# Four gated triangle layers: gate product out of PSUM on VectorE, centre and scale on GpSimd; layer 1 blocks stored channel by channel, masked two rows at once

## What was changed

1. `output` of layers 0 and 1. Before, ScalarE wrote the transposed chunk with its gain and bias from PSUM to a tile wt in SBUF, VectorE multiplied odd chunks by the gate and GpSimd even ones, VectorE scaled every chunk, and GpSimd centred it. Now ScalarE writes gain and bias back into the same PSUM bank, VectorE multiplies every chunk by the gate from there, and GpSimd both centres and scales. TensorE's next transpose into a bank waits for the gate product.
2. Layer 1's blocks. Stage, left and right are laid out channel outside, row position inside (16 bf16 values in a run), as in the other layers, not row position outside. The copy packed_left is gone: TensorE reads its moving operand from the loaded block. The ring of packed grows from 2 to 4.
3. GpSimd masks both rows of a chunk of layer 1 in one instruction (128x1024), which writes pairs of neighbouring row positions. Layer 0 keeps one row at a time.
4. `project` of layers 0 and 1. The f16 part hi is a second product of zs and R (R in PSUM) and comes first; before, it was a cast of xn. Layer 3 keeps the cast.

```diff
@@ -436,7 +436,7 @@
         r_terms = sb("r_terms", [P, 2, CH], BF16)
         xn, hi, lo = sb("xn", [P, 2, CH]), sb("hi", [P, 8, CH], F16), sb("lo", [P, 8, CH], F16)
         sig, gates = sb("sig", [P, 4, CH]), sb("gates", [P, 4, CH])
-        by_row = low == BF16
+        paired = low == BF16
         stage = sb("stage", [P, 2, 2, 2, 2, C // HG, SEG * HG], low)
         Z, VAR, R, GATE = ps[0][:, 0, :], ps[0][0:2 * BATCH, 1, :], ps[1][:, 0, :], ps[1][:, 1, :]
         PAIR = [ps[2], ps[3]]
...
@@ -456,8 +456,6 @@
         def staged(b, q, row):
 
             at = q % SCH * ROWS + row
-            if by_row:
-                return stage[:, b].rearrange("p g b l n (i h) -> p (g b) (l n) i h", h=HG)[:, :, :, at, :]
             return stage[:, b].rearrange("p g b l n (h i) -> p (g b) (l n) h i", h=HG)[:, :, :, :, at]
 
         def bodies_of(eng, step):
...
@@ -689,10 +687,14 @@
                 m = i * BODY + q
                 dve.wait_ge(c["spread_done"].sem, c["spread_done"](m + 1))
                 dve.wait_ge(c["lo_done"].sem, c["lo_done"](m - 1))
+                if masked:
+                    dve.wait_ge(c["gate_mm_done"].sem, c["gate_mm_done"](m - 7))
+                    dve.tensor_tensor(hi[:, q % 8, :], zs[:, q % 16, :], R, ALU.mult).then_inc(c["hi_done"].sem, 1)
                 dve.tensor_tensor(xn[:, q % 2, :], zs[:, q % 16, :], R, ALU.mult).then_inc(c["xn_done"].sem, 1)
                 dve.wait_ge(c["xn_done"].sem, c["xn_done"](m + 1))
-                dve.wait_ge(c["gate_mm_done"].sem, c["gate_mm_done"](m - 7))
-                dve.tensor_copy(hi[:, q % 8, :], xn[:, q % 2, :]).then_inc(c["hi_done"].sem, 1)
+                if not masked:
+                    dve.wait_ge(c["gate_mm_done"].sem, c["gate_mm_done"](m - 7))
+                    dve.tensor_copy(hi[:, q % 8, :], xn[:, q % 2, :]).then_inc(c["hi_done"].sem, 1)
                 dve.wait_ge(c["hi_done"].sem, c["hi_done"](m + 1))
                 dve.tensor_tensor(lo[:, q % 8, :], xn[:, q % 2, :], hi[:, q % 8, :], ALU.subtract).then_inc(c["lo_done"].sem, 1)
 
...
@@ -743,10 +745,26 @@
                     pool.tensor_tensor(staged(b, q, row), product, mk,
                                        ALU.mult).then_inc(c["lr_done"].sem, 1)
 
+                def mask_rows(i, q):
+                    m = i * BODY + q
+                    b = q // SCH
+                    if q % SCH == 0:
+                        pool.wait_ge(c[f"lr_out{b}"].sem, c[f"lr_out{b}"](i * 16 * SEG_PARTS))
+                    pool.wait_ge(c["pair_read"].sem, c["pair_read"](m * 2 + 2))
+                    slot, at = 2 * q % 4, q % SCH * ROWS
+                    product = sig[:, slot:slot + 2, :].rearrange("p r (c e) -> p c e r", c=4)
+                    by_g = k["mask"][:].rearrange("p g b i -> p (g b) i")
+                    mk = by_g[:, :, bass.ds(m * ROWS, ROWS)].unsqueeze(2).to_broadcast([P, 4, P, ROWS])
+                    rows = stage[:, b].rearrange("p g b l n (h i) -> p (g b) (l n h) i", h=HG)[:, :, :, at:at + ROWS]
+                    pool.tensor_tensor(rows, product, mk, ALU.mult).then_inc(c["lr_done"].sem, 2)
+
                 with pool.Fori(0, bodies) as i:
                     for q in range(BODY):
-                        for row in range(ROWS):
-                            mask_pair(i, q, row)
+                        if paired:
+                            mask_rows(i, q)
+                        else:
+                            for row in range(ROWS):
+                                mask_pair(i, q, row)
 
     fold.finish()
     for s in range(4):
...
@@ -899,12 +917,10 @@
 
     turns = H // HG // 2
     rounded_first = low == BF16
-    RING = 2 if turned or low == BF16 else 4
+    RING = 2 if turned else 4
     with ExitStack() as ctx:
-        by_row = low == BF16
         left = ctx.enter_context(nc.sbuf_tensor(f"left{n}", [P, 2, 2, S // SEG, HG * SEG], low))
         right = ctx.enter_context(nc.sbuf_tensor(f"right{n}", [P, 2, 2, S // SEG, HG * SEG], low))
-        packed_left = ctx.enter_context(nc.sbuf_tensor(f"packed_left{n}", [P, RING, 2, S], low)) if by_row else None
         packed = ctx.enter_context(nc.sbuf_tensor(f"packed{n}", [P, RING, 2, S], low))
         rounded = ctx.enter_context(nc.sbuf_tensor(f"rounded{n}", [P, 4, 2 * S], BF16)) if rounded_first else None
         right_t = ctx.enter_context(nc.sbuf_tensor(f"right_t{n}", [P, 2, 2, S], F32)) if turned else None
...
@@ -915,8 +931,6 @@
 
         def rows_of(block, s, h):
 
-            if by_row:
-                return block[:, s].rearrange("p b s (i h) -> p b s i h", h=HG)[:, :, :, :, h]
             return block[:, s].rearrange("p b s (h i) -> p b s h i", h=HG)[:, :, :, h, :]
 
         def rounded_of(slot):
...
@@ -961,7 +975,7 @@
                     for kb in range(2):
                         stationary = (right_t[:, h % 2, kb, jb * P:jb * P + P] if turned
                                       else packed[:, h % RING, kb, jb * P:jb * P + P])
-                        moving = packed_left[:, h % RING, kb, :] if by_row else rows_of(left, s, h)[:, kb]
+                        moving = rows_of(left, s, h)[:, kb]
                         last = pe.matmul(ps[h % 4 // 2][:, h % 2, jb * S:jb * S + S], stationary,
                                          moving, start=(kb == 0), stop=(kb == 1))
                 last.then_inc(c["tri_done"].sem, 1)
...
@@ -987,8 +1001,6 @@
                     dve.wait_ge(load.sem, load(t * 32 + 32))
                 free = c["tr_done"] if turned else c["tri_done"]
                 dve.wait_ge(free.sem, free(ch + 1 - RING))
-                if by_row:
-                    dve.tensor_copy(packed_left[:, h % RING].rearrange("p b (s i) -> p b s i", i=SEG), rows_of(left, s, h))
                 dve.tensor_copy(packed[:, h % RING].rearrange("p b (s i) -> p b s i", i=SEG),
                                 rows_of(right, s, h)).then_inc(c["packed"].sem, 1)
 
...
@@ -1078,7 +1090,7 @@
         centered = sb("centered", [P, RING, 2, 4, H]) if gate_first else None
         scaled = sb("scaled", [P, RING, 2, 4, H])
         if gate_first:
-            wt, u = sb("wt", [P, RING, CH]), sb("u", [P, RING, CH])
+            u = sb("u", [P, RING, CH])
         else:
             u, og = sb("u", [P, RING, CH]), sb("og", [P, RING, CH])
         bn = sb("bn", [P, BATCHES, 2, TOK, 3])
...
@@ -1093,17 +1105,6 @@
             at = q % BATCH * 2 * ROWS
             return values[:, q // BATCH % BATCHES, :, at:at + 2 * ROWS, :].to_broadcast([P, 2, 2 * ROWS, H])
 
-        def gated(q):
-            return c["gated_odd"] if q % 2 else c["gated_even"]
-
-        def gate_input(eng, i, q):
-            m = i * BODY + q
-            eng.wait_ge(c["wt_copied"].sem, c["wt_copied"](m + 1))
-            load = c[f"gc_in{q % RING}"]
-            eng.wait_ge(load.sem, load(i * 64 + (q // RING + 1) * 16))
-            eng.wait_ge(c["out_mm_done"].sem, c["out_mm_done"](m - 3))
-            eng.tensor_tensor(u[:, q % RING], wt[:, q % RING], gs[:, q % RING, :], ALU.mult).then_inc(gated(q).sem, 1)
-
         def bodies_of(eng, step):
 
             with eng.Fori(0, bodies - 1) as i:
...
@@ -1171,12 +1170,13 @@
                 dve.reciprocal(rs[:, b % BATCHES].rearrange("p b t -> p (b t)"), std[:, b % BATCHES]).then_inc(c["ln_scale"].sem, 1)
                 dve.wait_ge(c["ln_scale"].sem, c["ln_scale"](batch + 1))
 
-            def scale(i, q):
-                m = i * BODY + q
-                dve.wait_ge(c["centered"].sem, c["centered"](m + 1))
-                dve.wait_ge(c["wt_done"].sem, c["wt_done"](m - 3))
-                dve.tensor_tensor(scaled[:, q % RING], centered[:, q % RING], per_token(rs[:].unsqueeze(4), q),
-                                  ALU.mult).then_inc(c["scaled"].sem, 1)
+            def gate_input(i, q):
+                m = i * BODY + q
+                dve.wait_ge(c["wt_copied"].sem, c["wt_copied"](m + 1))
+                load = c[f"gc_in{q % RING}"]
+                dve.wait_ge(load.sem, load(i * 64 + (q // RING + 1) * 16))
+                dve.wait_ge(c["out_mm_done"].sem, c["out_mm_done"](m - 3))
+                dve.tensor_tensor(u[:, q % RING], TURNED[q % 4], gs[:, q % RING, :], ALU.mult).then_inc(c["gated"].sem, 1)
 
             def gate_output(i, q):
                 m = i * BODY + q
...
@@ -1213,10 +1213,8 @@
                     statistics(i, q + STAT)
                 if more(CENTER) and (q + CENTER) % BATCH == 0:
                     invert(i, (q + CENTER) // BATCH)
-                if gate_first and more(SCALE):
-                    scale(i, q + SCALE)
-                if gate_first and more(GATED) and (q + GATED) % 2 == 1:
-                    gate_input(dve, i, q + GATED)
+                if gate_first and more(GATED):
+                    gate_input(i, q + GATED)
                 if not gate_first and more(OUTGATED):
                     gate_output(i, q + OUTGATED)
                 if counted and not gate_first:
...
@@ -1259,7 +1255,12 @@
```

(56 more changed lines are left out.)

## The computation

```
xn    = layernorm(gn(x))
left  = (xn @ w_left)  * mask * sigmoid(xn @ w_lgate)
right = (xn @ w_right) * mask * sigmoid(xn @ w_rgate)
out   = einsum('bikh,bjkh->bijh', left, right)       # layer 1: left, right in bf16
x     = x + (layernorm(out) * sigmoid(xn @ w_ogate)) @ w_out
```

## Baseline

| what | value |
|---|---|
| median of three runs | 2304.58 us (2304.43 to 2307.56) |
| profiled execution: its own time, its span | 2313.06 us, 2311.3 us |
| mean granted clock of TensorE, share of full speed | 0.927 |
| busy over the span: PE, DVE, ACT, POOL | 79%, 73%, 57%, 36% |
| layer 1 project (706 to 1008 us): PE, DVE, POOL busy | 270.79, 261.09, 129.10 us |
| layer 1 triangle (1020 to 1146 us): PE, DVE, ACT, POOL busy; clock | 66.19, 111.18, 39.49, 37.48 us; 0.50 |
| layer 0 output (524 to 675 us): PE, DVE, ACT, POOL busy | 137.58, 149.78, 123.22, 133.46 us |
| mean of one: cast of hi (L695), DVE, 192 of them | 826 ns |
| mean of one: masking of one row (L743), POOL, layer 0 f32, layer 1 bf16 | 1073 ns, 1048 ns |
| mean of one: product of STT (L710) to sig, DVE, 256 of them | 746 ns |
| mean of one: rounding copy out of PSUM in the layer 1 triangle (L1045), ACT | 597 ns |

### Its profile

How to read it: one execution, slowest core, us unless ns; L and a number is a source line. 1 busy time by engine, 2 the same in 40 slices (tenths; PEclk the granted TensorE clock), 3 DMA queues, 4 the chain that set the end, 5 groups by cost and what they waited for, 6 DMA issues and landing times. The chain is left out here.

```text
span 2311.3 us, 40999 instructions
## 1 busy us (share of the span) xinstructions
PE 1831.8 (79%) x10305; PEld 971.3 (42%) x10389; DVE 1689.4 (73%) x3299; ACT 1309.9 (57%) x2413; POOL 821.6 (36%) x740
## 2 busy tenths in 40 slices
PE   0999983997988999836599788677699998399766
PEld 0243432884442444322244466443233334288432
DVE  7699893229975988959999677378678889344675
ACT  0678772556876777733388666333277786244322
POOL 0144443007961444433389400048400000000599
PEclk9999997998999999975599899799899999799999
DMA  7368768657992555473189789669827686855599
GB/s 318 98 208 247 228 191 274 279 218 255 337 317 85 166 180 175 135 252 151 43 292 339 255 287 318 227 237 391 308 90 235 209 261 191 278 218 218 181 355 337
DMA packets 353475, 542.25 MB, mean 235 GB/s; under 512 B 23627, under 2 KB 205518, under 8 KB 345686
## 3 DMA queue, kind: packets, MB, share of 16 engines
q1 hardware_dynamic: 353366, 541.01, 68.3%
HBM read 314.43 MB, written 226.49 MB: 234 GB/s over the span
## 5 line engine op out<-in xcount | busy, mean ns | idle before, releaser
L743 POOL TENSOR_TENSOR stage<-sig,mask 128x512 f32<-128x512 f32 (+1 forms) x256 | 264.4, 1060 | 443.1 <-DVE sig L710 443.1
L1262 POOL TENSOR_TENSOR out_scaled<-O,out_rs 128x128 f32<-128x128 f32 (+1 forms) x128 | 91.8, 719 | 733.1 <-DVE out_rs L1171 731.9
L564 PE MATMUL ps<-w_heads,hi 64*128 64x256 f16 x3072 | 292.2, 273 | 38.7 <-DVE sig L710 27.6
L1047 ACT ACTIVATE O<-ps 128x512 f32 (+1 forms) x144 | 151.7, 1054 | 235.2 <-PE ps L965 235.2
L627 ACT ACTIVATE sig<-ps,largest 128x512 f32<-128x512 f32 x384 | 246.5, 691 | 54.4 <-PE ps L564 52.9
L608 ACT ACTIVATE zs<-ps,shift 128x512 f32<-128x512 f32 x192 | 131.7, 686 | 213.7 <-PE ps L532 213.7
L1302 PE MATMUL ps<-ident,out_scaled 128*128 128x128 f32 (+1 forms) x1024 | 163.2, 284 | 107.5 <-POOL out_scaled L1262 84.1
L992 DVE COPY packed<-right 128x512 f32<-128x512 f32 (+1 forms) x208 | 117.1, 575 | 167.2 <-DMA right<-left_right 117.0
L1253 POOL TENSOR_TENSOR out_centered<-O,out_bn 128x512 f32<-128x512 f32 x128 | 179.6, 1422 | 156.8 <-DVE out_bn L1163 150.0
L564 PEld LDWEIGHTS ps<-w_heads,hi 64*128 64x128 f16 x3072 | 154.1, 95 | 183.3 <-issue 68.9
L1302 PEld LDWEIGHTS ps<-ident,out_scaled 128*128 128x128 f32 (+1 forms) x1024 | 113.0, 133 | 279.7 <-POOL out_scaled L1262 162.2
(11 more groups left out here) (138 smaller groups left out, 3654.1 us busy)
## 6 DMA issues: line engine op xcount, KB each, us to landing
left_right<-stage SPq DMA_DIRECT2D x128, 512.0 KB, 6.3
out_gs<-gate SPq DMA_DIRECT2D x256, 256.0 KB, 4.6
gate<-gates SPq DMA_DIRECT2D x96, 512.0 KB, 2.9
x_dram<-out_xo SPq DMA_DIRECT2D x192, 256.0 KB, 5.0
out_xs<-x_dram SPq DMA_DIRECT2D x192, 256.0 KB, 4.6
left<-left_right SPq DMA_DIRECT2D x22, 2048.0 KB, 7.9
right<-left_right SPq DMA_DIRECT2D x22, 2048.0 KB, 12.2
xs<-x_dram SPq DMA_DIRECT2D x64, 512.0 KB, 4.2
```

Of the source, the lines that this page charges most:

```text
L564: last = pe.matmul(PAIR[row][:, g, kb * S:kb * S + S], tokens[half, q % 8, at:at + P], k["w_heads"][half, part, :], start=(step == 0), sto ...
L743: pool.tensor_tensor(staged(b, q, row), product, mk, ALU.mult).then_inc(c["lr_done"].sem, 1)
```

## Timing with the edit

Run time went down by 2.9%.

The changed kernel takes 2239.3 us (median of four, 2237.09 to 2241.74) against 2306.07 us of the kernel before on the same chip: ratio 0.9708, 95% interval 0.9693 to 0.9724, 66.8 us less.

The account below looks back on a forecast made before the run. The prediction took VectorE to bound layer 1's triangle and the output stages of layers 0 and 1, with TensorE busy in the projection. It summed 2304.6 - 49 (triangle) - 13 (output) - 3 (projection) = 2240 us, range 2218 to 2266.

Parts of the forecast that it names:

- dropping the left copy and a faster right copy save 49 us: Layer 1's triangle, bound by VectorE: 1.67 us a channel falls to 0.9 over 64 channels, 49 us less.
- the output stages gain 0.1 us a chunk, 13 us: Output of layers 0 and 1: about 2.3 us a chunk falls to 2.2, over 128 chunks 13 us less.
- a subtraction that keeps its 1.42 us: Output of layers 0 and 1: GpSimd would then need 2.46 us a chunk, and this part costs 20 us instead.
- the f16 product gives 3 us at most: Projection: a 0.83 us cast becomes a 0.68 us product on VectorE, with TensorE busy 271 of 302 us.
- the mask is off the path: Layer 1's projection: masking two rows at once stays near 2.1 of 4.7 us a chunk on GpSimd.
- slower if GpSimd's writes of two bf16 elements cost more than double: Layer 1's projection: say 6 us a chunk against 4.7, growing by 83 us to 2322 us; slower had chance 0.03.

## Looking back

### Why the prediction came out right, and where its steps were wrong

The forecast was 2240 us and 2239.3 us was measured. The direction was right, and so were the two stages that bring the gain, layer 1's triangle and the output stages of layers 0 and 1. Several prices inside them were not, and the projection of layer 1 became longer, not shorter. That the sum fell within 1 us is luck: the output stages gained 4.7 us more than forecast, the projections 1.9 us less, and the weights, layer 0's triangle and layers 2 and 3, put at nothing, 4.8 us. These figures are from the profiled executions, which lie 71.4 us apart where 65 us was forecast; the medians lie 66.8 us apart.

**Main cause.** 47.9 of the 71.4 us between the profiled spans lie in layer 1's triangle, where VectorE was busy in 90 of 90 us. The blocks laid out with 16 bf16 values in a run carry most of it: with the left copy and the ring of two kept and only the layout changed, the stage went from 109.9 to 75.6 us. Dropping that copy then took it to 64.2 us. With the ring of four it is 62.0 us, but the same code of this stage took between 60.8 and 67.1 us in three kernels, so no gain from the ring is shown.

**Step: dropping the left copy and a faster right copy save 49 us.** The sum (47.9 us) was right and its division wrong. The left copy was put at 647 ns and turned out to be worth 0.18 us a channel in the new layout. The right copy had taken 939 ns, an average over copies of about 0.61 us with GpSimd idle and of about 1.34 us beside GpSimd's cast of O; the prediction took the figure as the price of the reads alone. It put the new copy at 421 ns, as in the f32 layers. Alone this copy holds VectorE for 0.24 us, but in the stage for 0.65 us on average (0.73 us by its records, which overlap), as every second one waits for GpSimd's cast. The predicted 0.9 us a channel came out at 0.91, but the prediction did not derive it: VectorE's work came to 0.8 us there, and TensorE's at half clock to 1.03 us, by which the stage would have become 41 us shorter, not 49. In fact TensorE had the clock 1.00 from 1040 to 1080 us and was busy 26.5 of 40 us, and VectorE stayed busy 40 of 40 us, much of it waiting. With GpSimd's casts moved to VectorE the stage shrank by 6.9 us more, to 55.1 us, and the kernel took 2234.3 us.

The Trainium skill, "VectorE: DVE Perf Modes", section "The perf-mode tier table (the rule you actually need)", puts a copy inside SBUF at four values a cycle in bf16 and two in f32; the section "What auto-detection actually checks" wants 16-bit values at step 1 for the faster one. The traces agree in the order of the two, with GpSimd's casts out of the way: 0.28 us in bf16 runs of 16 and 0.42 us in f32. With one bf16 value every 32 bytes the copy took 0.61 us, longer than in f32.

**What the prediction did not see: TensorE's reads.** It treated the layout as help to VectorE's copy only. With the old layout and no left copy, TensorE read one bf16 value every 32 bytes and needed 0.45 us for a matmul of 256 columns against 0.26 us at the same clock of 0.50; the stage took 120.4 us, longer than the 109.9 us before the change. Dropping the copy pays only in the new layout. The Trainium skill, "Advanced Engine Details and Errata", section "Memory Cachelines", says that SBUF delivers full rate only where reads fall at least twice into the same 16 bytes; this run agrees with it.

**Step: the output stages gain 0.1 us a chunk, 13 us.** The mechanism was right and the size a little low: 8.5 + 9.2 = 17.7 us, a period of 2.155 us, with TensorE busy 80 of 80 us. GpSimd's subtraction took 1.05 us and its scaling 1.04 us, put at 1.1 and 1.05 us in the sum. The condition by which this step would have lost time, a subtraction that keeps its 1.42 us, comes true when the gate product reads SBUF: with that alone undone the subtraction took 1.50 us, the product 1.37 us, each output stage 170.2 us and the kernel 2276.9 us. So moving the scaling to GpSimd and all gate products to VectorE costs about 7 us a layer by itself, and the operand left in PSUM is worth 16 us a layer. The Trainium skill, "SBUF — State Buffer", section "SBUF: two separate sides", describes an access to SBUF that VectorE's products of two SBUF operands and its fast copies share with GpSimd, given to one of them for a whole instruction, for the products where GpSimd's instruction reads SBUF as well; the 691 against 1368 ns here, and the copies that end with GpSimd's cast, agree.

**Step: the f16 product gives 3 us at most, and the mask is off the path.** This step failed. GpSimd's mask of two rows takes 2.04 us a chunk, as forecast, and GpSimd is idle for over half of the time, but beside the mask VectorE's cast or its two-operand subtraction stands still: the subtraction took 1408 ns where it had taken 692 ns, the cast, where it was put back, 1816 ns where it had taken 960 ns. Masking two rows at once, together with the new layout of the blocks, cost layer 1 7.1 us (304.4 to 311.4 us) with the f16 part as a product, and 27.8 us (308.1 to 335.8 us) with it as a cast; what each of the two costs alone was not tested. The product is worth 4.8 us in layer 0 and, beside the wide mask, 24.4 us in layer 1: with the cast alone restored the kernel took 2270.5 us. The net was +3.4 us in layer 1 and -4.4 us in layer 0, 1.1 us less in all where 3 us had been put, so the sum hid the error.

**Condition: slower if GpSimd's writes of two bf16 elements cost more than double.** They don't: 2038 ns for 128x1024 against twice 1048 ns.

### What to carry to other kernels

When VectorE sets a stage's pace, first ask how its copies read: a layout with neighbouring 16-bit values in a run was worth 34 us here, the removal of a whole copy 11 us, and in the old layout TensorE's reads of the block in place cost more than the copy had. A busy VectorE or GpSimd may be standing still: look in the timeline whether the instruction of one ends just after that of the other, and price an operation moved between them with the wait it will cause, not with its mean alone. A product that takes one operand from PSUM, with GpSimd working beside it, kept its 0.69 us where the same product from SBUF took 1.37 us and GpSimd's subtraction went from 1.05 to 1.50 us.

### What the runs showed of the hardware that was not expected

- With one bf16 value every 32 bytes as moving operand, a matmul of 128x256 took 0.45 us at clock 0.50, packed 0.26 us.
- In that run TensorE was busy in 80 of 80 us by the profile and its granted clock stayed at 0.50 (1.2 GHz), while after the change, busy 26.5 of 40 us, it had 1.00 (2.4 GHz). The Trainium skill, "TensorE: Matmul & The Clock Gate", section "What's actually happening", has the clock set by how busy the array has been of late; by the profile's busy times these two rows go the other way. The cause of the difference was not tested.
- The same triangle code of layer 1 took 62.0, 67.1 and 60.8 us in three kernels that differ elsewhere, at mean granted clocks of 0.93, 0.86 and 0.97. Which of the two, time or clock, followed the other was not tested.
- A VectorE cast of 0.43 us lasted 1.78 us beside one GpSimd instruction of 2.04 us.
- Taking 32 casts from GpSimd and giving them to the fully busy VectorE made the stage 6.9 us shorter.
